# Attention scores of a two-FFN block: keys, queries and shifts as scaled fp16 parts, and the out product moved to the end of its loop body

## The chip, the cores and the metric

One Trainium2 chip, all 8 cores, each with the same program and no communication: a core gets the 2048 tokens rotated so that its own 256 come first, and returns those 256. The metric is the device time of the slowest core in microseconds (us).

## What is computed

```python
x = z                                              # (1, 2048, 128)
x = x + 0.5 * ffn(layernorm(x), w_gate, w_up, w_down)   # hidden 384, silu(gate) * up
x = x + attn(layernorm(x), ...)
x = x + 0.5 * ffn(layernorm(x), w_gate, w_up, w_down)
# attn: 16 heads of 64
q = z @ wq @ fcq_w + fcq_b                         # k and v alike
scores = einsum('bihd,bjhd->bhij', q, k) / sqrt(64)
out = einsum('bhij,bjhd->bihd', softmax(scores), v).reshape(b, n, 16 * 64)
return out @ fco_w + fco_b
```

## The kernel before

The five engines run programs written out by hand; semaphores tie them. **The head** (to about 60 us) does the first FFN over all 2048 tokens in four token blocks, the second norm, and folds the head weights: MH holds fcq times fck for pairs of heads, so that keys need only the 64 columns of z @ wk. Its order on each engine is one of the lists TENSOR_BEFORE, SCALAR_BEFORE, VECTOR_BEFORE and POOL_BEFORE. Step names: H0 i hidden chunks of the FFN, D0 i its output for token block i, T0/T1 i transposes, ln1 i statistics (VectorE) and factors (GpSimd) of the second norm, HP0 i the remainder of a hidden chunk that GpSimd splits off for D0 1 and D0 2, MH i folded weights, TQ 0 and K i, V i, qp i queries and keys and values, M i a maximum of a tile of scores, shift and nm the first block's shift. Steps with a PSUM bank take four banks in rotation, in the order of TENSOR_BEFORE, and a step waits until its bank's last user is done.

**The bodies.** There are 8 blocks (pairs of heads by 256 queries, 512 columns) of 8 steps; a step t is two tiles of 128 keys. The loop runs in double bodies of four steps: in TensorE's loop of line 1328, scores(t) to scores(t+3) (lines 1233 and 1234: two fp32r matmuls per tile, the second with the queries' rounding remainders and two rows of shift), products_hi of steps t-2 to t+1 (L1278, fp16), then products_lo_and_sums of the same four (L1302, L1305: four matmuls of 32 columns side by side, the 32-column group). Between them stand maxima of later blocks' scores (L1048, or L1056 as two 64-row halves side by side, a pair); the table `room` in units_behind says how many at which slot. Every second body has an out job (L1262, fp32): the finished block's product with fco.

Each score step has its PSUM pair: scores(t) waits for the second Exp of t-2. ScalarE runs two Exps per step (L702 to fp16 Ph, L712 to fp32 Pf), GpSimd subtracts (L540) to give the low part Pl, VectorE takes maxima (L833), computes shifts (shift_stage), copies sums (L959) and adds out products (L914). From step 52 on VectorE takes half of GpSimd's remainders. SP moves copies of K and queries to the other half of the partitions, and shifts and sums by DMA.

Of the kernel before, what the change touches and what calls it, by code (L numbers as in the profile page):

```python
# [23 lines left out]
P = 128  # L24
# [5 lines left out]
T_RANGE = 32768.0  # L30

# [34 lines left out]
SHIFT_STAGES = 6  # L66
# [11 lines left out]
def maxima(block, first, last):  # L78
# [12 lines left out]
    "H0 4", "wvT 0", "T0 2", "H0 5", "D0 0", "H0 6", "H0 7", "T0 3", "H0 8", "fkT 0", "wvS 0", "D0 1", "H0 9",  # L91
    "H0 10", "MH 0", "H0 11", "T1 0", "D0 2", "TQ 0", "V 0", "K 0", "qp 0", "D0 3", "MH 1", "T1 1", *maxima(0, 0, 2),
# [14 lines left out]
    "biases 0", "H0 4", "wvT 0", "T0 2", "H0 5", "D0 0", "H0 6", "H0 7", "ln1 0", "T0 3", "H0 8", "D0 1", "H0 9",  # L107
    "ln1 1", "H0 10", "D0 2", "H0 11", "ln1 2", "qp 0", "V 0", "K 0", "D0 3", "ln1 3", *maxima(0, 0, 3), "K 1",
# [4 lines left out]
    "ln0 0", "ln0 1", "ln0 2", "ln0 3", "HP0 3", "HP0 4", "HP0 5", "HP0 6", "ln1 0", "HP0 7", "HP0 8", "ln1 1",  # L113
# [5 lines left out]
           "rewarm", "xb", "shift")  # L119
# [74 lines left out]

UNIT_SLOTS = ("first scores", "second scores", "first product", "second product", "third scores", "third product",
# [3 lines left out]
def units_behind(cycle, what):  # L199
# [34 lines left out]
def build(nc, z, wq, wk, wv, fcq_w, fcq_b, fck_w, fck_b, fcv_w, fcv_b, fco_w, fco_b, w_gate, w_up, w_down,  # L234
          out):
    ctx = ExitStack()
    with ctx:
# [11 lines left out]
        K_below = sb("K_below", [P, SEQ], F32R)  # L249
# [52 lines left out]
        aback = sb("aback", [P, 1])  # L302
        GG = sb("GG", [P, HEADS * EMBED])
# [4 lines left out]
        KK = sb("KK", [P, SEQ], F32R)  # L308
        K1 = sb("K1", [P, SEQ], F32R)
# [54 lines left out]
        shift_chain = sem("shift_chain")  # L364
# [121 lines left out]
        def _(pool):  # L486
# [920 lines left out]
```

## Time and profile before

| | us |
|---|---|
| median of 3 runs (lowest to highest) | 234.57 (234.4 to 235.75) |
| the profiled execution | 235.57 |
| its span, slowest core (all cores) | 233.4 (231.4 to 233.4) |
| TensorE busy | 223.2 |
| ScalarE busy | 175.3 |
| GpSimd busy | 164.5 |
| VectorE busy | 155.5 |

Times of rows are microseconds from the start of the span. The end of a matmul is modelled and neighbours overlap, so start plus duration of one row is compared with that of the next. In a row, `out<-in` are names of the program, then the operand shapes; in brackets is idle time just before on that engine, and what ended it.

### The profile page before, as it was taken

Reading aid. Unit: us, or ns where it says so; the run is one execution under the profiler, and the core shown is the slowest. Engines: PE = TensorE matmul, PEld = TensorE weight load, DVE = VectorE, ACT = ScalarE, POOL = GpSimd, SP = SyncE. Lnnn points to the kernel's source line nnn. Section 1 sums busy time; section 2 is a strip of 40 time slices with the busy share of each in tenths; the row PEclk is TensorE's granted clock in tenths of the full one; section 3 lists DMA queues with packets and bytes.
Section 4 is the critical chain, followed back from the end, with each engine's and each line's share of the span. In section 5 each row is a group of like instructions: output and inputs, shape, how many; then the busy total and the mean of one; then the engine's idle time right before and its main releaser. Section 6 shows DMA issues by size and latency. Waiting matters only on the chain.

```text
span 233.4 us, 4368 instructions; the slowest of 8 cores (231.4 to 233.4 us)
## 1 busy us (share of the span) xinstructions
PE 223.2 (96%) x1538; PEld 142.3 (61%) x1538; DVE 155.5 (67%) x373; ACT 175.3 (75%) x252; POOL 164.5 (70%) x128
## 2 busy tenths in 40 slices
PE   7899999999999999999999999999999999999972
PEld 7757678677664656557555665655656564545662
DVE  0699786998686577748747865875776575535442
ACT  2489999877895978688497857959777797997320
POOL 6346752817799789897968969888896986776010
PEclk9999999999999999999999999999999999999999
DMA  5870003253100000000000000000000000000000
GB/s 140 208 185 1 1 3 67 55 120 83 40 3 0 0 3 1 1 3 2 1 3 0 1 5 0 1 5 0 0 3 1 0 1 3 1 2 3 0 0 25
DMA packets 15240, 5.67 MB, mean 24 GB/s; under 512 B 9241, under 2 KB 14514, under 8 KB 15218
## 3 DMA queue, kind: packets, MB, share of 16 engines
q1 hardware_dynamic: 14274, 4.79, 10.5%
q10 hardware_dynamic: 944, 0.59, 1.0%
q8 instruction: 13, 0.21, 0.4%
q14 instruction: 9, 0.07, 0.1%
HBM read 3.09 MB, written 0.13 MB: 14 GB/s over the span
## 4 chain that ended last, share of the span: by engine, by line
PE 87%; DVE 4%; DMA 2%; ACT 2%; issue 2%; POOL 1%; POOLq 0%; ACTq 0%; DVEq 0%
PE banks L1233 14%; PE banks L1234 12%; PE banks L1302 12%; PE banks L1278 11%; PE banks L1048 9%; PE banks L1056 5%; PE banks L1041 5%; PE banks L1121 3%; PE banks L1262 3%; PE banks L1020 3%; DMA X<-in_z 2%; PE banks L1145 2%; PE banks L1157 2%; PE banks L1173 1%; PE banks L1200 1%
## 5 line engine op out<-in xcount | busy, mean ns | idle before, releaser
L540 POOL TENSOR_TENSOR Pl<-work,Ph 128x1024 f16<-128x1024 f32 (+1 forms) x63 | 126.3, 2029 | 23.1 <-ACT work L712 22.8
L833 DVE TENSOR_REDUCE pm<-banks 128x1 f32<-128x512 f32 x128 | 84.9, 687 | 38.1 <-PE banks L1056 23.4
L702 ACT ACTIVATE Ph<-banks 128x1024 f16<-128x1024 f32 x64 | 66.3, 1036 | 25.6 <-PE banks L1234 25.4
L712 ACT ACTIVATE work<-banks 128x1024 f32<-128x1024 f32 x63 | 65.6, 1041 | 0.6 <-POOL Pl L540 0.5
L1233 PE MATMUL banks<-QQ,KK 128*128 128x512 f32 x128 | 54.7, 428 | 1.1 <-DVE QL L898 0.5
L1234 PE MATMUL banks<-QL,K 66*128 66x512 f32 x128 | 50.8, 397 | 0.0
L1278 PE MATMUL banks<-Ph,TT 128*128 128x512 f16 x128 | 38.1, 384 | 0.0
L1048 PE MATMUL banks<-KK,QQ 128*128 128x512 f32 x80 | 36.7, 476 | 0.0
L1233 PEld LDWEIGHTS banks<-QQ,KK 128*128 128x128 f32 x128 | 24.2, 189 | 12.8 <-issue 5.4
L1302 PE MATMUL banks<-Pl,TT 128*32 128x512 f16 x256 | 31.0, 381 | 0.0
L1305 PE MATMUL banks<-Pl,ones 128*32 128x512 f16 x128 | 30.9, 381 | 0.0
L1305 PE MATMUL banks<-Ph,ones 128*32 128x512 f16 x128 | 30.9, 381 | 0.0
L1234 PEld LDWEIGHTS banks<-QL,K 66*128 66x128 f32 x128 | 24.3, 190 | 4.1
L1302 PEld LDWEIGHTS banks<-Pl,TT 128*32 128x32 f16 x256 | 11.2, 96 | 15.3 <-issue 5.0
L1048 PEld LDWEIGHTS banks<-KK,QQ 128*128 128x128 f32 x80 | 15.4, 196 | 7.8 <-issue 1.6
L1278 PEld LDWEIGHTS banks<-Ph,TT 128*128 128x128 f16 x128 | 7.8, 98 | 16.9 <-issue 13.9
L953 DVE TENSOR_TENSOR Pl<-work,Ph 128x512 f16<-128x512 f32 x11 | 9.8, 894 | 8.7 <-ACT work L712 7.5
L1312 PE MATMUL banks<-ident 128*128 128x128 f32 x90 | 13.7, 311 | 1.5 <-POOL ident L492 1.5
L1312 PEld LDWEIGHTS banks<-ident 128*128 128x128 f32 x90 | 12.7, 223 | 2.0 <-POOL ident L492 1.5
L1056 PE MATMUL banks<-K_below,QQ 64*128 64x512 f32 x24 | 12.1, 503 | 0.3 <-DVE pm L833 0.3
L1056 PE MATMUL banks<-KK,QQ 64*128 64x512 f32 x24 | 12.2, 508 | 0.0
L516 POOL TENSOR_SCALAR var_eps<-meanvar 128x4 f32<-128x4 f32 (+1 forms) x9 | 2.0, 227 | 14.3 <-DVE meanvar L759 13.9
(146 smaller groups left out, 309.0 us busy)
## 6 DMA issues: line engine op xcount, KB each, us to landing
X<-in_z SPq DMA_DIRECT2D x4, 256.0 KB, 7.2
QQ<-QQ SPq DMA_DIRECT2D x16, 64.0 KB, 2.0
fo_u<-in_fco_w SPq DMA_DIRECT2D x1, 512.0 KB
K<-KK SPq DMA_DIRECT2D x4, 128.0 KB, 2.3
K_below<-KK SPq DMA_DIRECT2D x4, 128.0 KB, 2.3
QL<-shift_parts SPq DMA_DIRECT2D x28, 1.0 KB, 2.0
moved_sums<-fo_u SPq DMA_DIRECT2D x28, 1.0 KB, 2.0
fq<-in_fcq_w SPq DMA_DIRECT2D x1, 256.0 KB, 4.1
```

The lines of the kernel that those rows point to most:

```text
L540: nc.gpsimd.tensor_tensor(Pl[:, t % RING, part], Pf[:, t % 2, part], Ph[:, t % RING, part], ALU.subtract).then_inc(lo_ready, 1)
L702: nc.scalar.activation(Ph[:, t % RING, :].rearrange("p (k q) -> p k q", k=KPS), scores, ACT.Exp)
L712: nc.scalar.activation(Pf[:, t % 2, :].rearrange("p (k q) -> p k q", k=KPS), scores, ACT.Exp).then_inc(exp_done, 1)
L833: return nc.vector.reduce_max(pm[:, block_ % 2, tile, chunk:chunk + 1], full, AXX)
L1048: return nc.tensor.matmul(full, every(QQ, QB * block_ + first_of(tile)), KK[:, tokens(chunk)], start=True, stop=True)
L1056: return nc.tensor.matmul(full, every(QQ, QB * block_ + first_of(tile))[half(a), :], keys[half(a), tokens(chunk)], start=True, stop=True)
L1233: nc.tensor.matmul(S[t % 2][:, k, :], KK[:, keys], QQ[:, tokens(g)], start=True, stop=False)
L1234: last = nc.tensor.matmul(S[t % 2][:, k, :], K1[0:SCORE_ROWS, keys], QL[0:SCORE_ROWS, tokens(g)], start=False, stop=True)
L1278: nc.tensor.matmul(UB, TT[:, KPS * js + k, :, :].rearrange("p a d -> p (a d)"), Ph[:, s % RING, QB * k:QB * (k + 1)], start=js == 0 and k ...
L1302: nc.tensor.matmul(UB[rows, :], TT[:, KPS * js + k, 0, rows], lo, start=False, stop=final, skip_group_check=True)
L1305: last = nc.tensor.matmul(SUMB[32 * n:32 * (n + 1), :], ones16[:, :], part, start=first, stop=final)
L1312: nc.tensor.matmul(bank[:, 0:P], ident[:, :], ident[:, :], start=True, stop=True)
```

## The change

Keys, query parts and shift rows become fp16 (the tiles KK, K1, K_below, QQ, QL, shift_parts). So that they fit, keys and queries are scaled: VectorE takes the largest magnitudes of wk, wq, fck and folded fcq (tallest), TensorE transposes them, VectorE reduces them to four bounds (ranges), GpSimd works out three factors in seven operations, TensorE spreads them over the partitions (scales), VectorE takes reciprocals. K and TQ are scaled by them, and each Exp undoes it with a per-partition scale. The shift is divided by 32768 and split in two fp16 parts, against key rows that hold 32768. The out product goes from the middle of its body to its end, and that body's maxima are spread anew. Core of the diff:

```diff
-SHIFT_STAGES = 6
+SHIFT_STAGES = 7
 TENSOR_BEFORE: ... "T0 3", "H0 8", + "ranges 0", "fkT 0", ... "H0 11", + "scales 0", "T1 0", ...
 VECTOR_BEFORE: ... "D0 0", + "tallest 0", "H0 6", + "tallest 1", "H0 7", "ln1 0", "T0 3", "H0 8", + "ranges 0", "D0 1", ...
                    "H0 11", + "scales 0", "ln1 2", ...
 POOL_BEFORE:   ... "ln1 0", + "ranges 0", "HP0 7", "HP0 8", "ln1 1", ...
+def out_at_end(cycle):
+    return bool(products_due(cycle)) and cycle != LAST_DOUBLE
     room = {"second scores": len(units) > 8, "third product": len(units) > 9, "fourth scores": 0,
             "fourth product": 2, "remainders": 2}
+    if out_at_end(cycle):
+        room = {"fourth scores": len(units) > 8, "fourth product": 2, "remainders": 0}
-        KK = sb("KK", [P, SEQ], F32R)
+        KK = sb("KK", [P, SEQ], F16)
...
-        QQ = sb("QQ", [P, BLOCKS * QB], F32R)
+        QQ = sb("QQ", [P, BLOCKS * QB], F16)
...
+                elif what == "ranges":                               # GpSimd
+                    wait_emptied(pool, "ranges", 0)
+                    link(nc.gpsimd.tensor_scalar(safe_bounds[:, :], bounds[:, :], SMALLEST, None, ALU.max))
...
+                    nc.gpsimd.tensor_tensor(range_row[:, 2:3], range_row[:, 0:1], range_row[:, 1:2], ALU.mult
+                                            ).then_inc(ranges_ready, 1)
                 elif what == "TQ":                                   # ScalarE
-                    nc.scalar.copy(TQ[0:DK, :] ...
+                    act.wait_ge(scales_ready, 1)
+                    nc.scalar.activation(TQ[0:DK, :] ..., ACT.Copy, scale=scales[0:DK, 1:2])
-                nc.scalar.activation(Ph[:, t % RING, :]..., scores, ACT.Exp)
+                nc.scalar.activation(Ph[:, t % RING, :]..., scores, ACT.Exp, scale=scales[:, 2:3])
...
+                elif what == "tallest" and i == 0:                   # VectorE
+                    nc.vector.tensor_reduce(tallest[:, 0:2], w_in[:, 0:2, :], AXX, ALU.max, apply_absolute_value=True)
+                    dve.wait_ge(fc_in["fkT"], 16)
+                    nc.vector.tensor_reduce(tallest[0:DK, 2:3], fk[:, :], AXX, ALU.max, apply_absolute_value=True)
+                elif what == "tallest":
+                    nc.vector.tensor_reduce(tallest[:, 3:4], fqT[:, :, :].rearrange("p c d -> p (c d)"), ...
+                elif what == "scales":
+                    nc.vector.tensor_copy(scales[:, 2:3], full[:, 2:3])
+                    nc.vector.reciprocal(scales[:, 0:2], full[:, 0:2]).then_inc(free_of(what, i), 1)
+                    wait_emptied(dve, what, i)
+                    nc.vector.tensor_scalar(wk_scaled[:, :], w_in[:, 1, :], scales[:, 0:1], None, ALU.mult)
+                    nc.vector.tensor_copy(TQ[DK:DK + 1, :], scales[DK:DK + 1, 1:2].to_broadcast([1, OWN])
+                                          ).then_inc(scales_ready, 1)
...
+                    dve.wait_ge(shift_ready, 1)
+                    nc.vector.tensor_copy(first_shift[:, :, :], shift_parts[:, :, :]).then_inc(first_shift_ready, 1)
...
+                elif what == "ranges":                               # TensorE
+                    pe.wait_ge(tallest_ready, 1)
+                    for n in range(4):
+                        last = transpose(full[0:1, P * n:P * (n + 1)], tallest[:, n:n + 1])
+                elif what == "scales":
+                    pe.wait_ge(ranges_ready, 1)
+                    last = nc.tensor.matmul(full[:, 0:3], ones[0:1, :], range_row[:, :], start=True, stop=True)
                 elif what == "K":
-                    last = nc.tensor.matmul(full[0:DK, :], w_in[:, 1, :], X1T[:, own], start=True,
+                    pe.wait_ge(scales_ready, 1)
+                    last = nc.tensor.matmul(full[0:DK, :], wk_scaled[:, :], X1T[:, own], start=True,
...
                 products_hi(s + 2)
                 find_maxima(cycle, "third product")
-                for due in products_due(cycle):
-                    job(*due)
                 scores(t + 3)
...
                 find_maxima(cycle, "remainders")
+                for due in products_due(cycle):
+                    job(*due)
```

VectorE's loop moves its out job to the same place. What the change does to the order, at three places. VectorE in the head, from D0 0's residual (X) over the products H0 6 and H0 7 (Ph) to the first statistics of ln1 0; before:

```order
L864 SCALAR_TENSOR_TENSOR X<-banks,X 128x512 [waits gen_full1]
L788 SCALAR_TENSOR_TENSOR Ph<-banks,sg 128x512 [waits silu_ready,up_full]
L788 SCALAR_TENSOR_TENSOR Ph<-banks,sg 128x512 [waits h_lo_ready,silu_ready,up_full]
L756 BN_STATS stats<-X 128x6 [waits gen_free1]
L756 BN_STATS stats<-X 128x6 x3
```

The same stretch of VectorE after the change:

```order
L905 SCALAR_TENSOR_TENSOR X<-banks,X 128x512 [waits gen_full1]
L921 TENSOR_REDUCE tallest<-w_in 128x2 [waits watt_in,const_ready]
L923 TENSOR_REDUCE tallest<-fk 64x1 [waits fkT_in]
L827 SCALAR_TENSOR_TENSOR Ph<-banks,sg 128x512 [waits silu_ready,up_full]
L928 TENSOR_REDUCE tallest<-fqT 128x1 [waits gen_free2,gen_free1]
L827 SCALAR_TENSOR_TENSOR Ph<-banks,sg 128x512 [waits h_lo_ready,silu_ready,up_full]
L795 BN_STATS stats<-X 128x6 [waits gen_free1]
```

Two reductions stand ahead of H0 6 and one ahead of H0 7. GpSimd in the head, from the factors of ln1 0 to the remainders HP0 7 and HP0 8 (work); before:

```order
L515 TENSOR_SCALAR minus_mean<-meanvar 128x4 [waits stats_ready]
L516 TENSOR_SCALAR var_eps<-meanvar 128x4
L517 TENSOR_TENSOR rstd<-var_eps,minus_half 128x4 [waits pool_chain]
L520 TENSOR_TENSOR offset<-minus_mean,rstd 128x4 [waits pool_chain]
L531 TENSOR_TENSOR work<-Ph,work 128x512 [waits gen_full1,h_hi_ready] x2
```

The end of that stretch of GpSimd after the change:

```order
L542 TENSOR_TENSOR offset<-minus_mean,rstd 128x4 [waits pool_chain]
L586 TENSOR_SCALAR safe_bounds<-bounds 1x4 [waits gen_free3]
L587 TENSOR_SCALAR range_row<-safe_bounds 1x1 [waits pool_chain]
L588 TENSOR_SCALAR query_terms<-safe_bounds 1x1
L590 TENSOR_TENSOR query_terms<-safe_bounds 1x1
L592 TENSOR_TENSOR query_terms<-query_terms 1x1 [waits pool_chain]
L594 TENSOR_SCALAR range_row<-query_terms 1x1 [waits pool_chain]
L596 TENSOR_TENSOR range_row<-range_row 1x1 [waits pool_chain]
L553 TENSOR_TENSOR work<-Ph,work 128x512 [waits gen_full1,h_hi_ready] x2
```

The seven operations stand between ln1 0's factors and the two remainders. TensorE in a body with an out job, around scores(t+3); before:

```order
L1278 MATMUL banks<-Ph,TT 128x512 [waits exp_done]
L1278 MATMUL banks<-Ph,TT 128x512
L1262 MATMUL banks<-GG,fo_u 128x128 [waits u_copied,job_free]
L1262 MATMUL banks<-GG,fo_u 128x128 x3
L1233 MATMUL banks<-QQ,KK 128x512 [waits exp_done]
L1234 MATMUL banks<-QL,K 128x512
L1233 MATMUL banks<-QQ,KK 128x512
L1234 MATMUL banks<-QL,K 128x512
L1278 MATMUL banks<-Ph,TT 128x512 [waits exp_done]
```

The end of such a body and the start of the next, TensorE after the change (L1386 is the last of the 32-column group, L1314 and L1315 are scores):

```order
L1386 MATMUL banks<-Ph,ones 32x512
L1386 MATMUL banks<-Pl,ones 32x512
L1343 MATMUL banks<-GG,fo_u 128x128 [waits u_copied,job_free]
L1343 MATMUL banks<-GG,fo_u 128x128 x3
L1314 MATMUL banks<-QQ,KK 128x512 [waits exp_done]
L1315 MATMUL banks<-QL,K 128x512
```

The out product now stands between the group and the next body's scores, and no longer ahead of scores(t+3).

## Rows read from the trace of the kernel before

**Rows 1.** The page, part 1: busy time of each engine over the span.

```profile
PE 223.2 (96%) x1538; PEld 142.3 (61%) x1538; DVE 155.5 (67%) x373; ACT 175.3 (75%) x252; POOL 164.5 (70%) x128
```

**Rows 2.** Timeline of TensorE, a body without out: start, duration, line, operands.

```profile
115.39 0.51 PE L1233 MATMUL banks<-QQ,KK 128*128 128x512 f32 x1
115.73 0.40 PE L1234 MATMUL banks<-QL,K 66*128 66x512 f32 x1
...
120.46 0.52 PE L1233 MATMUL banks<-QQ,KK 128*128 128x512 f32 x1
...
122.07 0.51 PE L1056 MATMUL banks<-KK,QQ 64*128 64x512 f32 x1
...
122.51 0.39 PE L1302 MATMUL banks<-Pl,TT 128*32 128x512 f16 x2
...
124.35 0.51 PE L1056 MATMUL banks<-KK,QQ 64*128 64x512 f32 x1
...
124.79 0.51 PE L1233 MATMUL banks<-QQ,KK 128*128 128x512 f32 x1
```

**Rows 3.** Timeline of TensorE, fp16 matmuls of the FFN in the head.

```profile
24.53 0.38 PE L1041 MATMUL banks<-XT,w_t 128*128 128x512 f16 x1
24.75 0.38 PE L1041 MATMUL banks<-XTL,w_t 128*128 128x512 f16 x1
```

**Rows 4.** Timeline of TensorE, a body with out.

```profile
104.88 0.50 PE L1233 MATMUL banks<-QQ,KK 128*128 128x512 f32 x1
...
109.62 0.60 PE L1278 MATMUL banks<-Ph,TT 128*128 128x512 f16 x2
110.06 1.10 PE L1262 MATMUL banks<-GG,fo_u 128*128 128x128 f32 x8
110.91 0.48 PE L1233 MATMUL banks<-QQ,KK 128*128 128x512 f32 x1
```

**Rows 5.** Timeline of ScalarE, the Exps of t and t+1 in that body without out.

```profile
116.63 1.02 ACT L702 ACTIVATE Ph<-banks 128x1024 f16<-128x1024 f32 x1 [2.56 <-PE banks L1234]
...
119.36 1.04 ACT L712 ACTIVATE work<-banks 128x1024 f32<-128x1024 f32 x1
```

**Rows 6.** Groups by line and shape, ScalarE: busy, mean ns of one, idle before.

```profile
L723 ACT COPY fo_u<-banks 128x512 f32<-128x512 f32 x7 | 4.1, 586 | 2.8 <-PE banks L1305 2.8
...
L689 ACT ACTIVATE GG<-banks,aback 128x512 f32<-128x512 f32 x4 | 2.5, 684 | 0.5 <-PE banks L1200 0.5
```

**Rows 7.** Timeline of VectorE in the head: D0 0's residual, H0 6, H0 7.

```profile
22.57 0.69 DVE L864 SCALAR_TENSOR_TENSOR X<-banks,X 128x512 f32<-128x512 f32 x1 [0.19 <-PE banks L1121]
23.70 0.69 DVE L788 SCALAR_TENSOR_TENSOR Ph<-banks,sg 128x512 f32<-128x512 f32 x1 [0.44 <-ACT sg L608]
24.69 0.69 DVE L788 SCALAR_TENSOR_TENSOR Ph<-banks,sg 128x512 f32<-128x512 f32 x1 [0.30 <-ACT sg L608]
```

**Rows 8.** Timeline of GpSimd in the head: ln1 0's factors, HP0 7 and 8.

```profile
26.66 0.24 POOL L515 TENSOR_SCALAR minus_mean<-meanvar 128x4 f32<-128x4 f32 x1 [0.21 <-DVE meanvar L759]
26.96 0.23 POOL L516 TENSOR_SCALAR var_eps<-meanvar 128x4 f32<-128x4 f32 x1
...
28.54 2.27 POOL L531 TENSOR_TENSOR work<-Ph,work 128x512 f16<-128x512 f32 x2
```

**Rows 9.** Timeline of TensorE in the head: D0 2 and D0 3.

```profile
31.24 1.50 PE L1121 MATMUL banks<-w_down,work 128*128 128x128 f16 x24
...
35.82 2.84 PE L1121 MATMUL banks<-w_down_t,work 128*128 128x128 f32 x24
```

**Rows 10.** Timeline of VectorE at the head's end: its waits for TensorE.

```profile
53.39 2.00 DVE L833 TENSOR_REDUCE pm<-banks 128x1 f32<-128x512 f32 x3 [0.34 <-PE banks L1048]
55.83 0.69 DVE L833 TENSOR_REDUCE pm<-banks 128x1 f32<-128x512 f32 x1 [0.44 <-PE banks L1048]
...
59.63 0.68 DVE L898 CAST QL<-banks 2x512 fp32r<-2x512 f32 x1 [0.33 <-PE banks L1020]
```

**Rows 11.** Timeline of ScalarE, first and last Exps of the tail's last six steps.

```profile
203.24 1.02 ACT L702 ACTIVATE Ph<-banks 128x1024 f16<-128x1024 f32 x1 [0.53 <-PE banks L1234]
...
213.50 1.16 ACT L709 ACTIVATE work<-banks 128x512 f32<-128x512 f32 x2
```

More of the change, by code:

```diff
@@ L302, in build @@
         aback = sb("aback", [P, 1])
+        tallest = sb("tallest", [P, 4])
+        bounds = sb("bounds", [1, 4])
+        safe_bounds = sb("safe_bounds", [1, 4])
+        query_terms = sb("query_terms", [1, 3])
+        range_row = sb("range_row", [1, 3])
+        scales = sb("scales", [P, 3])
+        wk_scaled = sb("wk_scaled", [P, DK])
         GG = sb("GG", [P, HEADS * EMBED])
         bout = sb("bout", [P, EMBED])
-        KK = sb("KK", [P, SEQ], F32R)
-        K1 = sb("K1", [P, SEQ], F32R)
+        KK = sb("KK", [P, SEQ], F16)
+        K1 = sb("K1", [P, SEQ], F16)
         TT = sb("TT", [P, TILES, 2, DK], F16)
@@ L498, in _ @@
             fill(nc.gpsimd.memset(fkT[:, :, :], 0.0), 7)
+            fill(nc.gpsimd.memset(tallest[:, :], 0.0), 8)
             links = [0]
@@ L648, in around @@
                 elif what == "TQ":
-                    nc.scalar.copy(TQ[0:DK, :].rearrange("k (p u) -> k u p", u=OWN_TILES), take(
-                        act, what, i)[0:DK, 0:OWN].rearrange("k (u p) -> k u p", u=OWN_TILES)).then_inc(free_of(what, i), 1)
+                    act.wait_ge(scales_ready, 1)
+                    nc.scalar.activation(TQ[0:DK, :].rearrange("k (p u) -> k u p", u=OWN_TILES), take(
+                        act, what, i)[0:DK, 0:OWN].rearrange("k (u p) -> k u p", u=OWN_TILES), ACT.Copy,
+                                         scale=scales[0:DK, 1:2]).then_inc(free_of(what, i), 1)
                 elif what == "fkT":
@@ L701, in probabilities @@
                     wait_emptied(act, "D0", NTB - 1)
-                nc.scalar.activation(Ph[:, t % RING, :].rearrange("p (k q) -> p k q", k=KPS), scores, ACT.Exp)
+                nc.scalar.activation(Ph[:, t % RING, :].rearrange("p (k q) -> p k q", k=KPS), scores, ACT.Exp, scale=scales[:, 2:3])
                 if t >= 2:
@@ L824, in left_by_rounding @@
                 elif what == "K":
-                    to, full, hi = KK[DK:P, own], full[0:DK, :], KK[0:DK, own].bitcast(F32)
+                    to, full, hi = KK[DK:P, own], full[0:DK, :], KK[0:DK, own]
                 else:
@@ L995, in _ @@
                     unit_job(unit)
+                if out_at_end(cycle):
+                    for due in products_due(cycle):
+                        job(*due)
                 if block_ends(cycle + 1):
@@ L1341, in _ @@
                 find_maxima(cycle, "third product")
-                for due in products_due(cycle):
-                    job(*due)
                 scores(t + 3)
@@ L1350, in _ @@
                 find_maxima(cycle, "remainders")
+                for due in products_due(cycle):
+                    job(*due)
             t, g = 2 * LAST_DOUBLE, BLOCKS - 2
```

102 lines of the change are left out of this document (65 added, 37 removed).

## Prediction, before the changed kernel was run

> **What bounds the kernel now.** First the page's busy times: TensorE is busy for 96% of the span, and the next, ScalarE, for 75% [rows 1]. So time is won or lost where TensorE gets shorter or starts to wait. Matmuls overlap in the records, so I read cadence: the end (start plus duration) of one row against the end of the next. The timeline of a double body (four steps t to t+3) without an out product runs from score to score in 9.40 us, 115.39 to 124.79 [rows 2], one with an out product in 10.51 us (104.88 [rows 4] to 115.39 [rows 2]). Inside, three prices are to be read.
>
> A 512-column fp32r matmul ends 0.23 us after the one before (115.90, 116.13 [rows 2]); an fp16 one comes every 0.215 us [rows 3]. Where the array's tiling changes, more is paid: the score matmul after the pair of 64-row maxima ends 0.44 us after it (124.86, 125.30 [rows 2]), but the fp16 32-column group after such a pair only 0.32 us (122.58, 122.90 [rows 2]). So a change of tiling shows about 0.21 us extra into fp32r and 0.10 us into fp16; I read this as the weight load that nothing covers. The out product takes 0.94 us (110.22 to 111.16), and the score matmul behind it ends 0.23 us later [rows 4].
>
> The bound behind TensorE is ScalarE's chain. scores(t+3) may overwrite its banks only when the second Exp of t+1 has ended: it ends at 120.40 [rows 5], and the first matmul of t+3 at 120.98 [rows 2]. That is 0.58 us later, as tight as the wait gets. TensorE and ScalarE are therefore already level at this point of the body; in a body with out the out product covers it.
>
> **The change, part by part, against 235.57 us of the profiled execution** (span 233.4; the median of the runs is 234.57, 1.0 below).
>
> *Exp with a pointer scale.* Every Exp now takes its scale from scales[:, 2:3]. The nearest pair of rows: a plain 512-column copy takes 586 ns, the one ACTIVATE from PSUM with a pointer scale 684 ns [rows 6]. The Exps start every 0.91 us ((119.36 - 116.63)/3 [rows 5]); from below the pointer could cost nothing in a run, from above 0.10. I take 0.095, near the upper end because that row is the same engine, source and operand form: 1.00 us per Exp. The Trainium skill (ScalarE: Activation LUTs, What ACT_TABLE_LOAD costs) gives 93 ns for each pointer operand, and 186 ns + 0.833 ns a column, less 93 ns between neighbours, for the rest; by it the cadence would be 1.04 us rather than 1.00, and the sum 2 us higher. The rows' 0.91 without a pointer is already below the 0.946 of that rule, so I keep the rows.
>
> *fp16 parts in the bodies.* Each score and maxima matmul saves 0.02, each change of tiling into one of them 0.11. Counted from the end of the last matmul before a body, a body with out becomes: first score after a pair 0.32, three more 0.65, so Exp(t) starts at 1.00; the second Exp of t+1 starts three Exps later, at 4.00, and ends at 5.14; first matmul of t+3 0.55 later, 5.69; three more 0.65; two fp16 products 0.43; pair of maxima 0.32; 32-column group 0.32 + 7 x 0.217 = 1.84; out product 0.94 + 0.2 for the uncovered fp32 load = 1.14. Sum 10.07 against 10.51: -0.44. TensorE alone would reach t+3 at 0.11 + 25 x 0.215 = 5.5, so ScalarE ends last. A body without out starts behind the out product (no change of tiling): Exp(t) at 0.90, t+3 at 5.59, then 0.65 + 0.43 + 0.32 + 1.84 + 0.32 = 3.56: 9.15 against 9.40, -0.25. Without ScalarE's wait it would be 8.5.
>
> So moving out to the end uncovers the Exp wait in its body, which two more single maxima now fill, and saves a change of tiling or two. On VectorE the out job now holds back only the next body's first maximum, whose bank has one in reserve; GpSimd, busy for 70% of the span [rows 1], keeps its work in a body.
>
> Sums: four full bodies with out -1.75; the one with nine maxima -0.1, since VectorE ends last there; four without out -1.0; the two with nine maxima (-0.35, -0.45) -0.8; the first body, already ScalarE's, -0.15. The body with out 5 has only two maxima: nothing fills the wait, which was covered by out before, so it is about 9.75 (10.07 without the pair) against some 9.0 (10.51 less two singles and two pairs): +0.75. The tail from scores of the third last body on is one run of thirteen Exps, from 203.24 to the pair at 213.50 [rows 11]: 13 x 0.095 = 1.2, less about 0.45 for an earlier start and a wait inside: +0.75. The body before it: 0. **Bodies and tail: -2.3.**
>
> *The scale's chain in the head.* VectorE gets three maxima of 128, 1024 and 520 columns; by 0.66 us per 512, 2.00 for three [rows 10], some 2.0 us, 1.35 before H0 6 and 0.6 before H0 7. H0 6 and H0 7 waited 0.44 and 0.30 for ScalarE [rows 7], so everything behind is about 1.0 late: ln1 0 ends at 27.6, H0 8's product at 28.8, bounds at 29.4. On GpSimd ln1 0's factors then start at 27.7 instead of 26.66 and end near 29.6; seven small operations follow at 0.30 each (26.66 to 26.96 [rows 8]; less if the tensor-tensor ones are quicker), to 31.6. Queued behind them are HP0 7 and HP0 8, 2.27 together: from 28.54 [rows 8] to 31.6, ending at 33.85. D0 2 on TensorE needs HP0 8: 31.24 [rows 9] becomes 33.9. Then VectorE must do D0 2's residual, H0 11's product and the four scale operations before K 0 and ScalarE's TQ may go: scales at 37.3, qp 0 at 38.3, D0 3 at 38.9 instead of 35.82 [rows 9]: +3.0. It contains the four transposes and the little matmul (0.6), and D0 1, which now sits in T0 3's bank and waits for its XTL until 28.2; neither ends last.
>
> Behind that the head is level between TensorE and VectorE: VectorE waited 0.34, 0.44 and 0.33 for TensorE [rows 10], which the faster maxima can take back, but the shift and its copy have three more small operations (0.6). I take -0.4. From below the head is +1.3 (GpSimd's operations at half price, ln1 0 caught up), from above +3.6. **Head: +2.6.**
>
> *At nothing:* the DMAs of K, queries and shifts move half the bytes on the same queue in the same number, and nobody waits for them in the bodies; GpSimd's subtractions keep their columns; the c scale is one operand.
>
> Sum: 235.57 + 2.6 - 2.3 = 235.9 profiled, 234.9 against the median.
>
> **Rivals.**
> 1. *Faster: the pointer is free in a run of Exps, or the head's chain is hidden.* With Exps at 0.91 the bodies are TensorE's: 9.9 with out (0.3 of it VectorE) and 8.75 without, the body of out 5 +0.4, the tail -0.35: bodies and tail -5.5 instead of -2.3, 231.7. A head at +1.3 instead gives 233.6, both 230.4. For it: Exps overlap their neighbours. Against: [rows 6]. 0.28.
> 2. *Slower: the price of a new tiling is not the load.* If it stays 0.21 into fp16, a body with out loses 0.2 and one without 0.2 more, over thirteen bodies +2.6: 237.5. The Trainium skill (TensorEngine Tiling, Key Properties) says that changing the tiling mode drains the engine; by that rule the price would not hang on the type. The rows speak for the load: 0.32 into fp16 against 0.44 into fp32r, each right behind a pair [rows 2]. 0.10.
> 3. *Slower: VectorE ends last in bodies with out.* Ahead of the second half of their pair it now has two maxima left over, a copy, six maxima and eight shift operations: 8 x 0.66 + 0.7 + 8 x 0.2 = 7.6 us, if none overlaps; TensorE gets there after 6.75. It decides from about 6.8 on: +0.7 in each of five, 238.4. Back to back a maximum needs less than alone, which speaks against. 0.12.
>
> **How the numbers follow.** The forecast, within 1% of before, has 0.50; faster 0.28; slower 0.22. One per cent (2.3 us) is about what a measurement of this kernel can tell from no change. The likeliest case's own range is 233 to 237; the range reaches to rival 1 with a free pointer (231) and to rivals 2 and 3 (238).
>
> **What would show it.** Exps starting every 1.00 us (right) or 0.91; fp16 scores every 0.215; the first score after a pair at 0.32 or 0.43; the first matmul of t+3 following an Exp's end by 0.55 in bodies without out; D0 3 starting near 39; the second half of the pair in bodies with out late by more than 0.1 (rival 3). The forecast is wrong if qp 0 starts before 37, or if the Exp cadence is not 1.00.

## The result, and the profile after

The changed kernel takes **240.37 us** (median, 240.05 to 240.66) against 235.06 for the kernel before on the same chips: a ratio of 1.0241, interval [1.0216, 1.0266]. The forecast was 234.9 with a range of 231.0 to 238.3; the measured time lies above the range.

First the page of the profile after, to be read against [rows 1]: TensorE's share fell from 96% to 92% though its work shrank by only 4 us, so it waits somewhere. The row of the granted clock says where to look: the two slices from 78 to 90 us stand at 0.7 and 0.6.

```profile
PE 219.0 (92%) x1544; PEld 113.2 (47%) x1544; DVE 164.9 (69%) x397; ACT 185.5 (78%) x252; POOL 164.9 (69%) x136
...
PEclk9999999999999769999999999999999999999999
```

Next TensorE's timeline, a row from each place where the sum can be cut: the first score, and the first matmul of the 32-column group (Pl, TT) of the first two double bodies. First of the kernel before, then after.

```profile
60.57 0.47 PE L1233 MATMUL banks<-QQ,KK 128*128 128x512 f32 x1 [0.54 <-DVE QL L898]
71.82 0.39 PE L1302 MATMUL banks<-Pl,TT 128*32 128x512 f16 x2
82.20 0.39 PE L1302 MATMUL banks<-Pl,TT 128*32 128x512 f16 x2
```

```profile
63.90 0.38 PE L1314 MATMUL banks<-QQ,KK 128*128 128x512 f16 x1 [1.02 <-DVE QL L967]
74.90 0.39 PE L1383 MATMUL banks<-Pl,TT 128*32 128x512 f16 x2
91.14 0.39 PE L1383 MATMUL banks<-Pl,TT 128*32 128x512 f16 x2
```

The span grew by 5.3 us (233.4 to 238.7). Cut at these rows: up to the first score +3.33; to the first group -0.25; **from the first group to the second +5.86 (10.38 to 16.24)**; from there to the last group (before 82.20 to 216.15, after 91.14 to 222.80) -2.29; the rest -1.35, nearly all of it the landing of the last store (3.6 us from its issue to the span's end in the one execution, 2.3 in the other). Below, "first body" is the stretch from the first group to the second.

VectorE's timeline of that stretch shows the shift of block 1 (start, duration, line; the release of an idle stretch in brackets), GpSimd's the subtractions that ran meanwhile (2.1 us each; the first row holds two, the second row is the later one of them), TensorE's the two halves of a pair of maxima.

```profile
76.13 0.16 DVE L832 TENSOR_REDUCE shift<-tops 128x4 f32<-128x8 f32 x1
76.33 1.42 DVE L848 TENSOR_SCALAR shift_rest<-shift 128x4 f32<-128x4 f32 x1
77.66 2.16 DVE L849 TENSOR_SCALAR shift_parts<-shift 128x4 f16<-128x4 f32 x1
79.85 0.16 DVE L832 TENSOR_REDUCE shift_rest<-shift_parts 128x4 f32<-128x4 f16 x1
...
80.24 0.17 DVE L855 CAST shift_parts<-shift 128x4 f16<-128x4 f32 x1
```

```profile
75.58 4.22 POOL L562 TENSOR_TENSOR Pl<-work,Ph 128x1024 f16<-128x1024 f32 x2
...
77.67 2.13 POOL L562 TENSOR_TENSOR Pl<-work,Ph 128x1024 f16<-128x1024 f32 x1
```

```profile
76.75 0.39 PE L1128 MATMUL banks<-KK,QQ 64*128 64x512 f16 x1
81.06 0.60 PE L1128 MATMUL banks<-K_below,QQ 64*128 64x512 f16 x1 [3.92 <-DVE pm L874]
```

Operations on four elements, one of them 2.16 us long, end with GpSimd's subtractions: 77.75 with the one that ends near 77.7, 79.82 with the one that ends at 79.80. The cast at 80.24, when GpSimd has run dry, takes 0.17. VectorE's next maximum is late, so TensorE's second half waits 3.92 us for its bank. The same shift in the kernel before was six reductions of 0.16 each, 72.65 to 73.79, under GpSimd subtractions all the same; one of them, and the four subtractions around them:

```profile
73.25 0.16 DVE L806 TENSOR_REDUCE shift<-shift 128x4 fp32r<-128x4 f32 x1
...
68.08 8.44 POOL L540 TENSOR_TENSOR Pl<-work,Ph 128x1024 f16<-128x1024 f32 x4
```

And then TensorE's clock falls, as the table by stretches shows (busy us and number of matmuls of PE first; the third number from the right is the granted clock):

```profile
78.00:80.00 2.00, 0.00 (x0) 0.00 (x0) 1.97 (x2) 0.00 (x0) 1.79 (x1) 1.00 0.00 0
80.00:82.00 2.00, 0.94 (x3) 0.23 (x3) 1.83 (x6) 0.00 (x0) 0.00 (x0) 0.64 0.04 0
82.00:84.00 2.00, 2.00 (x6) 0.76 (x5) 0.44 (x2) 0.48 (x1) 0.00 (x0) 0.50 0.12 1
84.00:86.00 2.00, 2.00 (x6) 0.76 (x5) 0.64 (x1) 1.99 (x3) 0.28 (x1) 0.50 0.00 0
86.00:88.00 2.00, 2.00 (x8) 0.75 (x6) 1.33 (x2) 1.78 (x2) 1.99 (x2) 0.66 0.00 0
```

At 0.50 (1.2 GHz) six matmuls fall into 2 us, where at full speed it is eleven (rows of the run with TensorE kept busy, below).

The rest of the forecast can be read off four more places. The 32-column group ends 0.31 behind the pair, and now the score matmul ends 0.32 behind one (113.27 against 112.95, all of 0.38 to 0.39), where [rows 2] had 0.44; scores come every 0.22. The Exps start 1.00 to 1.01 apart, where [rows 5] had 0.91. In bodies without out the first matmul of t+3 waits 0.1 to 0.24 us for the Exp of t+1 and ends 0.45 behind it (0.55 in the forecast); in bodies with out TensorE does not wait there, though the forecast had ScalarE end last in both. In the head D0 2 (33.90) and D0 3 (39.50) answer to [rows 9]; ahead of D0 3 the V product waits 0.95 for VectorE's reciprocal.

```profile
110.79 0.39 PE L1128 MATMUL banks<-K_below,QQ 64*128 64x512 f16 x1
111.10 0.39 PE L1383 MATMUL banks<-Pl,TT 128*32 128x512 f16 x2
...
112.95 0.39 PE L1128 MATMUL banks<-K_below,QQ 64*128 64x512 f16 x1
113.27 0.39 PE L1314 MATMUL banks<-QQ,KK 128*128 128x512 f16 x1
113.50 0.38 PE L1315 MATMUL banks<-QL,K 66*128 66x512 f16 x1
```

```profile
64.97 1.11 ACT L741 ACTIVATE Ph<-banks,scales 128x1024 f16<-128x1024 f32 x1 [0.88 <-PE banks L1315]
65.98 1.11 ACT L751 ACTIVATE work<-banks,scales 128x1024 f32<-128x1024 f32 x1
```

```profile
33.90 1.50 PE L1193 MATMUL banks<-w_down,work 128*128 128x128 f16 x24
...
36.92 1.10 PE L1238 MATMUL banks<-wv_scaled,X1T 128*128 128x64 f32 x8 [0.95 <-DVE scales L938]
...
38.96 0.70 PE L1254 MATMUL banks<-TQ,MH 65*128 65x256 f32 x2
39.50 2.84 PE L1193 MATMUL banks<-w_down_t,work 128*128 128x128 f32 x24
```

### The profile page after: what moved, and what is told of

It reads as the page before. It is cut to its first block, busy times and chain, and to the rows that moved or that the text cites. A ratio compares the mean times of both kernels' runs of the same rounds, so it can differ in the third digit from the quotient of the medians.

```text
span 238.7 us, 4412 instructions; the slowest of 8 cores (236.6 to 238.7 us)
## 1 busy us (share of the span) xinstructions
PE 219.0 (92%) x1544; PEld 113.2 (47%) x1544; DVE 164.9 (69%) x397; ACT 185.5 (78%) x252; POOL 164.9 (69%) x136
## 4 chain that ended last, share of the span: by engine, by line
PE 57%; DVE 15%; ACT 11%; issue 9%; DMA 3%; SPq 3%; POOLq 0%; DVEq 0%; POOL 0%; ACTq 0%
PE banks L1383 10%; DVE pm L874 7%; PE banks L1314 7%; PE banks L1315 6%; PE banks L1359 6%; ACT Ph L741 5%; PE banks L1120 5%; ACT work L751 4%; PE banks L1343 4%; PE banks L1193 3%; DMA fq<-in_fcq_w 3%; PE banks L1128 3%; PE banks L1113 3%; PE banks L1092 2%; PE banks L1226 2%
## 5 line engine op out<-in xcount | busy, mean ns | idle before, releaser
L741 ACT ACTIVATE Ph<-banks,scales 128x1024 f16<-128x1024 f32 x64 | 72.3, 1130 | 23.3 <-PE banks L1315 23.3
L751 ACT ACTIVATE work<-banks,scales 128x1024 f32<-128x1024 f32 x63 | 71.4, 1133 | 0.8 <-POOL Pl L562 0.8
L1314 PE MATMUL banks<-QQ,KK 128*128 128x512 f16 x128 | 49.7, 388 | 4.3 <-ACT work L751 3.0
L1315 PE MATMUL banks<-QL,K 66*128 66x512 f16 x128 | 49.7, 388 | 0.0
L1120 PE MATMUL banks<-KK,QQ 128*128 128x512 f16 x90 | 33.7, 389 | 1.1 <-DVE pm L874 0.5
L1386 PE MATMUL banks<-Ph,ones 128*32 128x512 f16 x128 | 30.9, 381 | 0.0
L1386 PE MATMUL banks<-Pl,ones 128*32 128x512 f16 x128 | 30.9, 381 | 0.0
L1314 PEld LDWEIGHTS banks<-QQ,KK 128*128 128x128 f16 x128 | 12.7, 100 | 25.4 <-ACT work L751 9.4
L1315 PEld LDWEIGHTS banks<-QL,K 66*128 66x128 f16 x128 | 12.7, 99 | 11.7 <-issue 0.8
L1120 PEld LDWEIGHTS banks<-KK,QQ 128*128 128x128 f16 x90 | 9.1, 102 | 16.9 <-DVE pm L874 8.4
L983 DVE SCALAR_TENSOR_TENSOR X<-banks,rsum,X 128x128 f32<-128x128 f32 x32 | 9.8, 346 | 10.1 <-PE banks L1343 9.8
L1128 PE MATMUL banks<-K_below,QQ 64*128 64x512 f16 x19 | 7.6, 399 | 4.0 <-DVE pm L874 3.9
```

The source lines that it names most:

```text
L741: nc.scalar.activation(Ph[:, t % RING, :].rearrange("p (k q) -> p k q", k=KPS), scores, ACT.Exp, scale=scales[:, 2:3])
L751: nc.scalar.activation(Pf[:, t % 2, :].rearrange("p (k q) -> p k q", k=KPS), scores, ACT.Exp, scale=scales[:, 2:3]).then_inc(exp_done, 1)
L1120: return nc.tensor.matmul(full, every(QQ, QB * block_ + first_of(tile)), KK[:, tokens(chunk)], start=True, stop=True)
L1128: return nc.tensor.matmul(full, every(QQ, QB * block_ + first_of(tile))[half(a), :], keys[half(a), tokens(chunk)], start=True, stop=True)
L1314: nc.tensor.matmul(S[t % 2][:, k, :], KK[:, keys], QQ[:, tokens(g)], start=True, stop=False)
L1315: last = nc.tensor.matmul(S[t % 2][:, k, :], K1[0:SCORE_ROWS, keys], QL[0:SCORE_ROWS, tokens(g)], start=False, stop=True)
```

## The experiments

Theory A: a scaling, copy or cast from SBUF to SBUF on VectorE cannot run while a GpSimd instruction runs; it ends when that ends. Below, such an operation is called held, and its extra time the hold. Theory B: the first body is long for another reason. All ratios are to the kernel before on the same chip.

### The three operations without the hold

The second scaling becomes a reduction over one element, the cast too, and the remaining scaling is issued in its form that also gives a running maximum.

```diff
-nc.vector.tensor_scalar(shift_rest[:, :, 0], shift[:, :], 1.0 / SHIFT_UNIT, None, ALU.mult)
-done = nc.vector.tensor_scalar(shift_parts[:, 0, :], shift[:, :], 1.0 / SHIFT_UNIT, None, ALU.mult)
+done = nc.vector.tensor_scalar(shift_rest[:, :, 0], shift[:, :], 1.0 / SHIFT_UNIT, None, ALU.mult,
+                               ALU.max, accum_out=shift_top[:, :])
 elif stage == 4:
+done = nc.vector.tensor_reduce(shift_parts[:, 0, :], shift_rest[:, :, 0:1], AXX, ALU.max)
...
-done = nc.vector.tensor_copy(shift_parts[:, 1, :], shift[:, :])
+done = nc.vector.tensor_reduce(shift_parts[:, 1, :], shift[:, :].unsqueeze(2), AXX, ALU.max)
```

> The changed kernel, with the three operations of the shift that took up to 2.16 us (two scalings and a cast, SBUF to SBUF on VectorE) written otherwise: one scaling that also gives a running maximum, and two reductions of one element in place of the second scaling and the cast; a shift has eight steps instead of seven. Theory A (such an operation does not start while a GpSimd subtraction of 2.1 us runs, and ends with it): all steps of the shift then take 0.25 us or less at any place, the first body (first remainder product to the next one's) goes from 16.24 us back to 10.2 to 10.6, TensorE's clock stays at full speed from 77 to 88 us, and the time is 234.0 to 235.5, level with the kernel before. Theory B (the first body is long for another reason: the longer chain of the shift as such, the faster matmuls, the slower Exps): the first body stays above 14 us and the time at 239 or more.

Measured: **234.11 us, ratio 0.9959 [0.9941, 0.9977]**; first body 10.33 (75.14 to 85.47). The scaling's line over its eight uses (minimum, median, maximum ns), then two stretches by engine:

```profile
L849 DVE TENSOR_SCALAR_CACHE_REDUCE shift_rest<-shift x8: 157/158/159, 60.7 to 188.7; 128x4 f32<-128x4 f32 x8
```

```profile
78.00:80.00 2.00, 1.85 (x8) 0.79 (x9) 1.52 (x4) 0.45 (x1) 2.00 (x1) 1.00 0.10 1
...
82.00:84.00 2.00, 1.90 (x10) 0.69 (x9) 1.54 (x3) 2.00 (x3) 2.00 (x2) 1.00 0.00 0
```

No operation is held, the clock stays at full speed, and 6.3 us are back. The chain is a step longer than the changed kernel's, so its length was not the cause. Theory B falls.

### The hold put into the kernel before

```diff
-done = nc.vector.tensor_reduce(shift[:, :, 1].bitcast(F32R), shift[:, :, 0:1], AXX, ALU.max, negate=True)
+done = nc.vector.tensor_scalar(shift[:, :, 1].bitcast(F32R), shift[:, :, 0], -1.0, None, ALU.mult)
...
-done = nc.vector.tensor_reduce(shift_parts[:, 0, :].bitcast(F32R), shift[:, :, 0:1], AXX, ALU.max)
+done = nc.vector.tensor_scalar(shift_parts[:, 0, :].bitcast(F32R), shift[:, :, 0], 1.0, None, ALU.mult)
...
-done = total(shift_parts[:, 1, :], shift[:, :, :])
+done = total(shift_low[:, :], shift[:, :, :])
+elif stage == 6:
+done = nc.vector.tensor_copy(shift_parts[:, 1, :], shift_low[:, :])
```

> The kernel before, with three steps of its shift written as the changed kernel writes them: two scalings and a copy in place of reductions, seven steps instead of six, nothing else changed. Theory A: the last of the shift's operations for block 1 wait for GpSimd's subtractions in the first body, 3 to 5 us together; the first body goes from 10.38 to 14 to 16.5 us, with a stretch at half clock behind it, and the time is 238.5 to 241.5 (+4 to +6). Theory B: one small step more in eight shifts, off TensorE's path: 235 to 235.7, no difference that can be told.

Measured: **256.99 us, 1.0939 [1.0903, 1.0976]**; the first body 16.46, as forecast, but four times the forecast loss in all. Here the hold strikes in every block behind the first: the two scalings' lines have medians of 1.78 and 2.08 us.

```profile
L807 DVE TENSOR_SCALAR shift<-shift x8: 370/1784/1966, 57.3 to 211.4; 128x4 fp32r<-128x4 f32 x8
L812 DVE TENSOR_SCALAR shift_parts<-shift x8: 170/2080/2102, 57.7 to 212.5; 128x4 fp32r<-128x4 f32 x8
```

So the reductions in which the kernel before writes its shift are worth 22 us to it. The expected loss was that of the first body alone; later bodies pay too here (the third 15.10 us where 9.60 stood, each of the next eight 1.1 to 2.0 us more), while in the changed kernel only the first body is long. The changed kernel's second scaling shows why:

```profile
L849 DVE TENSOR_SCALAR shift_parts<-shift x8: 156/157/2161, 60.7 to 196.1; 128x4 f16<-128x4 f32 x8
```

So Theory A is too strict as it stands. The second scaling follows the first with no wait between, and in seven of its eight uses it took 0.16 us, although the record of GpSimd's next subtraction begins before it ends; only for block 1 did it wait for that subtraction, on all eight cores alike. In the run above the second scaling is a step of its own that waits for the first and stands behind other work, so a subtraction is already running when it starts, and it is held in seven blocks of eight (1.6 to 2.1 us). This is read from the rows and was not tested by itself, and why it lost to GpSimd for block 1 stays open. Nor does every hold cost: for block 7 the first scaling and the cast took 1.36 and 1.60 us, and the bodies there stayed at 8.84 and 9.55, as without the hold.

### One operation held, and GpSimd's work in halves

The kernel without the hold, with the first scaling put back as it was:

```diff
-done = nc.vector.tensor_scalar(shift_rest[:, :, 0], shift[:, :], 1.0 / SHIFT_UNIT, None, ALU.mult,
-                               ALU.max, accum_out=shift_top[:, :])
+done = nc.vector.tensor_scalar(shift_rest[:, :, 0], shift[:, :], 1.0 / SHIFT_UNIT, None, ALU.mult)
```

> The kernel of the run with no held operation, with one plain scaling put back (the first of the three operations that were rewritten); the other two stay reductions. Theory A: in the first body that one waits for the end of the GpSimd subtraction that runs, 0.5 to 1.6 us; TensorE is idle for less than 2 us, the clock stays at full speed, the first body is 10.8 to 12 us instead of 10.33 (all three held: 16.24), the time 234.5 to 236. Theory B (it is not the wait, but a count or the form of the steps): the first body stays at 10.3 and the time at 234.1.

Measured: 238.27 us, 1.0136 [1.0115, 1.0157], above what Theory A gave. The cores tell why. TensorE's second half waits about as long on core 0 as on core 3, but on core 3 the clock falls behind it. Each core's second half, then its stretch from 82 us; core 0 first.

```profile
79.43 0.39 PE L1130 MATMUL banks<-K_below,QQ 64*128 64x512 f16 x1 [2.03 <-DVE pm L876]
...
82.00:84.00 2.00, 2.00 (x11) 0.92 (x10) 1.86 (x3) 2.00 (x3) 0.97 (x1) 1.00 0.01 0
```

```profile
80.42 0.39 PE L1130 MATMUL banks<-K_below,QQ 64*128 64x512 f16 x1 [1.81 <-DVE pm L876]
...
82.00:84.00 2.00, 2.00 (x6) 0.68 (x5) 0.69 (x1) 2.00 (x3) 0.00 (x0) 0.50 0.08 1
```

Core 0's first body is 11.58 us, 1.25 over the 10.33 without a hold: the hold alone. Core 3's is 12.75. Core 6 is like core 0; on the other six the clock fell (idle 1.74 to 2.02 us, first bodies of 12.7 to 13.0). Cores 1, 2, 3 and 5 lost the clock at 64 to 68 us as well, which made their way from the first score to the first group 12.27 us instead of 11.00; why there, in this run alone, was not settled.

In the changed kernel, each 128x1024 subtraction of GpSimd was cut in two:

```diff
-part = slice(0, QB if t in SHARED else KPS * QB)
-nc.gpsimd.tensor_tensor(Pl[:, t % RING, part], ..., ALU.subtract).then_inc(lo_ready, 1)
+for k in range(1 if t in SHARED else KPS):
+    part = slice(QB * k, QB * (k + 1))
+    last = nc.gpsimd.tensor_tensor(Pl[:, t % RING, part], ..., ALU.subtract)
+last.then_inc(lo_ready, 1)
```

> The changed kernel with each of GpSimd's subtractions of 128x1024 elements (2.1 us) issued as two of 128x512 (1.1 us each); VectorE's operations are untouched. Theory A (a scaling or cast waits for the end of the one GpSimd instruction that runs): none of the shift's operations takes more than 1.3 us instead of up to 2.16, the three in the first body together 2 to 3.3 us instead of 5.2, the first body 12.5 to 14.5 us, the time 237.5 to 239.5. If GpSimd held for as long as it has work to do, however it is cut (theory G): the three stay at 4.5 us or more and the time at 240 or more.

Measured: 240.59 us, 1.0213 [1.0177, 1.025]. The durations are Theory A's, none over 1.2 us; the time is not. (The 5.2 us of the expectation adds the longest of each; in the changed kernel's first body the three took 3.75.)

```profile
76.60 1.00 DVE L850 TENSOR_SCALAR shift_rest<-shift 128x4 f32<-128x4 f32 x1
77.51 1.19 DVE L851 TENSOR_SCALAR shift_parts<-shift 128x4 f16<-128x4 f32 x1
...
79.12 0.69 DVE L857 CAST shift_parts<-shift 128x4 f16<-128x4 f32 x1
```

The hold is one GpSimd instruction long, not as long as GpSimd has work. But over 0.16 each the three still cost 2.40 us instead of 3.26 (the changed kernel: 1.42 and 2.16, less two of 0.16), the clock fell all the same (0.50 from 80 to 86 us), and the first body only went to 15.29. Most of what it gained was lost later: there every second stretch from group to group takes 9.64 us, against 9.49 in the changed kernel, and the cast takes 0.79 instead of 0.65. Of the first body's 4.96 us over 10.33, 2.56 are not the hold; in the changed kernel 5.91 - 3.26 = 2.65 are not. That is the clock, if TensorE's idle stretch is its cause.

### TensorE kept busy through the hold

```diff
 for rows, due in enumerate(found):
+    if (cycle, slot, rows) == (1, "remainders", 1):
+        pe.wait_ge(exp_done, 5)
+        for _ in range(16):
+            nc.tensor.matmul(S[0][:, 0, :], KK[:, 0:P], QQ[:, tokens(0)], start=True, stop=True)
     job(*due, rows=rows)
```

> The changed kernel, all three operations held as there, with 16 matmuls of 512 columns that no one reads (into a scores bank that is free then) put in TensorE's queue just where it waits for VectorE in the first body: 16 x 0.215 = 3.4 us of the 3.9 it was idle. Theory K (of the 5.9 us that the first body lost, 3.26 are the held operations themselves, 1.42 + 2.16 less two of 0.16, and the remaining 2.65 are matmuls at 1.2 GHz behind the idle stretch): the clock stays at full speed from 78 to 88 us, the first body is 13.4 to 14.0 us instead of 16.24, the time 237.4 to 238.3. Theory L (the clock falls for another reason, or the loss is all in the held operations): the body stays at 16 us or more and the time at 240 or more.

Measured: **237.84 us, 1.0119 [1.0087, 1.0151]**, with the holds unchanged (1.41 and 2.17 us), the clock at 1.00 throughout and a first body of 13.48:

```profile
78.00:80.00 2.00, 2.00 (x11) 0.94 (x10) 1.97 (x2) 0.00 (x0) 1.85 (x1) 1.00 0.00 0
...
82.00:84.00 2.00, 2.00 (x11) 0.88 (x9) 1.12 (x3) 1.48 (x2) 0.00 (x0) 1.00 0.12 1
```

Theory K holds: of the first body's loss 3.2 us are held operations (13.48 against 10.33) and 2.8 the clock that fell behind TensorE's idle stretch (16.24 against 13.48). That is the slowest core. All eight cores of this run have 13.47 to 13.49, while the changed kernel's first bodies go from 14.82 to 16.37: the hold costs every core the same, the clock 1.3 to 2.9 us from core to core.

### The terms of the sum, one by one

The output product alone, moved in the kernel before; then put back in the kernel without the hold:

```diff
 # kernel before: with the changed kernel's rooms for the maxima
-for due in products_due(cycle):      # behind "third product"
-    job(*due)
 find_maxima(cycle, "remainders")
+for due in products_due(cycle):
+    job(*due)
```

> The kernel before, with the output product alone moved behind the 32-column group at its body's end and the maxima dealt out as in the changed kernel. Theory A (a change of tiling has a price of its own, about 0.4 us): bodies with the output product lose one change, 10.52 to about 10.1, in five of them: 232.5 to 233.5. Theory C (ScalarE's chain of Exps sets the body whatever TensorE does): the pair of a body with and one without stays at 19.9 us and the time at 234.5 to 235.5.

> The kernel of the run with no held operation, with the output product put back into the middle of its body and the maxima dealt out as before: the change without its second half. Theory A (the forecast's tiling term, -0.44 us for each of five bodies, is the move's own): 236 to 236.5. Theory C (both places cost the same, since the change of tiling is paid wherever the 32-column group ends, or ScalarE's Exps set the pair of bodies): a pair stays at 19.2 to 19.4 us and the time at 233.8 to 234.6.

Measured: 235.66 us, 1.002 [0.9998, 1.0042], and 235.28 us, 1.002 [1.0002, 1.0037]. In fp32r the move is worth nothing: a pair of bodies goes from 19.92 to 19.85 us. In 16 bits it is worth 1.4 us by the ratios (1.002 against 0.9959) and 0.6 by the traces (142.17 to 141.56 from the first group to the last), between the two theories: a pair 19.42 to 19.27, a loss of 0.81 at the body of out 5 and the one behind it (9.06 + 8.52 to 8.84 + 9.55), the rest in the early bodies with nine maxima. So of the pair's gain 0.15 is the move's and 0.50 the 16-bit matmuls', what the pointer in the Exps costs already taken off.

The Exps' scale from a column, in the kernel before:

```diff
-scores, ACT.Exp)
+scores, ACT.Exp, scale=ones[:, 0:1])
```

> The kernel before, with the scale of every Exp read from a column of ones instead of an immediate 1.0; nothing else changed. Theory A (the pointer costs 0.09 us in each Exp, also in a run of them, and the Exps set the bodies): 2 x 4 Exps in a double body, 0.7 us where ScalarE sets it; the bodies without the output product go from 9.40 to about 9.85, those with it stay near 10.52 since TensorE has slack for it there, the tail from the third last body on +1.0: 237.5 to 239.5. Theory D (the pointer is hidden in a run of Exps): 234.5 to 235.5.

Measured: 237.38 us, 1.0101 [1.0073, 1.013]. The groups of the two Exp lines (busy us, mean ns), which stood at 1036 and 1041 ns:

```profile
L703 ACT ACTIVATE Ph<-banks,ones 128x1024 f16<-128x1024 f32 x64 | 72.3, 1130 | 20.9 <-PE banks L1235 20.9
L713 ACT ACTIVATE work<-banks,ones 128x1024 f32<-128x1024 f32 x63 | 71.4, 1133 | 0.6 <-POOL Pl L540 0.6
```

0.092 to 0.094 us for each Exp, near the 0.098 of [rows 6], and it is paid in a run: Theory D falls; the 237.38 lies just under Theory A's 237.5. The same taken away, from a kernel without the hold and with constant scales:

```diff
-"tallest 0", "H0 6", "tallest 1", ..., "ranges 0", ...
+"scales 0", "H0 6", ...                      # one scaling of the key weights by 32
...
-ACT.Exp, scale=scales[:, 2:3])              # second run only
+ACT.Exp, scale=1.0 / (KEY_SCALE * QUERY_SCALE))
```

> The kernel of the run with no held operation, with scales written in as constants (32, 256 and 1/8192, about what the chain works out of these inputs): the three maxima over the weights, the transposes, the maximum of the row, GpSimd's seven operations, the product that spreads the row and the reciprocal are left out; the Exps still read their scale from a column. Theory A (the chain of the scales stands on the head's path): the first score moves from about 63.9 to 60.3 to 61.2 us, the time is 230.3 to 231.5. Theory H (TensorE and VectorE are level in the head, and most of the chain is hidden): 232.8 to 234.

> The kernel with constant scales, and the scale of every Exp an immediate too. Theory A (the pointer's 0.095 us in an Exp sets the bodies, and with 16-bit scores TensorE has less to do): a pair of bodies 18.5 to 19.0 us instead of 19.27, the tail 1.0 shorter, 226.5 to 228.8. Theory D (with 16-bit scores TensorE is the bound again, the pointer hidden): as the run with constant scales, within 0.5 us.

Measured: 230.72 us, 0.9816 [0.9797, 0.9835], and **227.63 us, 0.9687 [0.9663, 0.971]**. The chain of the scales costs 3.4 us (0.9959 to 0.9816): the first score is at 60.29 instead of 64.13. Of these 3.84 us 0.57 are there before D0 0 starts, ahead of the chain; from there to the first score it is 40.55 us instead of 43.82. The pointer costs another 3.1; the pair goes from 19.27 to 18.91. Its Exps start 0.92 apart:

```profile
113.59 1.02 ACT L744 ACTIVATE Ph<-banks 128x1024 f16<-128x1024 f32 x1 [2.57 <-PE banks L1319]
114.51 1.02 ACT L754 ACTIVATE work<-banks 128x1024 f32<-128x1024 f32 x1
```

These two fit these inputs only. For a version that keeps the scales' chain, two orders were mended on top of the kernel without the hold: VectorE takes up the scales ahead of D0 2, and out 5 stays in the middle of its body.

```diff
-"H0 10", "D0 2", "H0 11", "scales 0", "ln1 2",
+"H0 10", "scales 0", "D0 2", "H0 11", "ln1 2",
```

```diff
-return bool(products_due(cycle)) and cycle != LAST_DOUBLE
+return bool(products_due(cycle)) and len(units_of_double(cycle)) > 2
...
```

> The kernel of the run with no held operation, and VectorE's step that takes up the scales moved from behind the last hidden chunk to ahead of the last but one block of the first layer (D0 2), where VectorE waits 1.57 us for TensorE. Theory A (the V product's 0.95 us of idle is for that step): the idle ahead of V 0 is gone, the first score 0.8 to 1.2 us earlier, the time 232.8 to 233.5. Theory H (the head is held by something else behind it): 233.8 to 234.3.

> As the run before, and the output product of block 5, whose body has only two maxima, back in the middle of its body. By the forecast's term for that body (+0.75) and by the two runs with the product at the end and in the middle (8.84 + 9.55 us against 9.06 + 8.52 for the last two double bodies): 0.7 to 0.8 us less than the run before, 232.0 to 232.8. If the wait only moves on: level with it.

Measured: 233.44 us, 0.9919 [0.9893, 0.9944], and 233.12 us, **0.9904 [0.9878, 0.993]** with both. The V product no longer waits and the first score comes 0.77 earlier (63.36 against 64.13). The second edit shows in the trace (9.07 + 8.51 instead of 8.84 + 9.54, -0.80) but in the times by 0.3, within the intervals, and the time stays above the expected 232.0 to 232.8. This version beats both kernels: 0.96% under the kernel before and, by the two ratios, 3.3% under the changed one.

## Why the prediction was wrong, step by step

**The step that failed** is "the first body, already ScalarE's, -0.15", and beneath it the price of the shift: "three more small operations (0.6)" in the head, "eight shift operations ... 8 x 0.2" in rival 3. All were priced as reductions of 0.16 to 0.2. Three of them are scalings and casts, and under a GpSimd subtraction they took 1.42 and 2.16 us. The first body got 5.86 us longer instead of 0.15 shorter: 3.2 held, 2.8 clock. The clock had no term in the sum at all.

In the kernel after, the groups of VectorE by shape show it: three means of 0.4 to 0.66 us for four elements beside a reduction of sixteen elements in 0.16.

```profile
L855 DVE CAST shift_parts<-shift 128x4 f16<-128x4 f32 x8 | 5.3, 662 | 0.1
L848 DVE TENSOR_SCALAR shift_rest<-shift 128x4 f32<-128x4 f32 x8 | 5.1, 642 | 0.3
L849 DVE TENSOR_SCALAR shift_parts<-shift 128x4 f16<-128x4 f32 x8 | 3.3, 408 | 0.0
L837 DVE TENSOR_REDUCE tops<-pm 128x4 f32<-128x16 f32 x8 | 1.3, 164 | 0.1
```

Something of it could have been seen ahead. The trace of before had a sign of the same family: VectorE's own subtraction in the tail, one shape, 0.69 us by its median and 1.66 at most. Its three long ones (1.53, 1.66 and 1.12 us) are the three that start while a GpSimd subtraction runs, and each ends 0.54 to 0.55 us behind that.

```profile
L953 DVE TENSOR_TENSOR Pl<-work,Ph x11: 681/693/1655, 192.1 to 214.7; 128x512 f16<-128x512 f32 x11
```

The Trainium skill (SBUF — State Buffer, Who interferes with whom) states what the runs show: VectorE and GpSimd share a pair of ports that one instruction holds to its end; copies, casts and scalings can take it, a reduction never does on this chip, nor does the scaling that writes out its accumulator, and an operation with two SBUF inputs meets a GpSimd instruction that reads SBUF. The trace agrees: 2.16, 0.16, 0.158 and 1.66 us. The forecast weighed other pages and left out the one that spoke against this change.

**The head, +2.6.** Measured +3.33 to the first score on the slowest cores; 0.20 of it is there when D0 0 starts (19.69 and 19.89), ahead of the change, and from D0 0 to the first score it is +3.1 on every core (40.9 to 44.0). The path was the one described, and close: HP0 7 and 8 behind GpSimd's seven operations (31.47, forecast 31.6), D0 2 at 33.90 (33.9), qp 0 at 38.96 (38.3), D0 3 at 39.50 (38.9). The 0.6 that was missed arises between D0 2 and qp 0, where the V product waits 0.95 us for a bank that the scales' step holds; the run with the earlier step took that away (-0.77). Behind D0 3 the head gained 0.35 (24.75 to 24.40), forecast 0.4. The chain as a whole is worth 3.3 to 3.4 us, not 3.0.

**Bodies and tail, -2.3.** Without the first body -2.54 in the trace (-0.25 and -2.29), forecast -2.15. A pair of bodies gained 0.55 (19.92 to 19.37), and 0.65 without the hold; forecast 0.69. The Exps' cadence (1.00 forecast, 1.00 to 1.01 measured), the fp16 cadence, 0.32 into a score and the 0.75 lost at out 5 (0.8) all held. What the working credited to the place of the output product is mostly the 16-bit matmuls': the move alone in the kernel before gave nothing, and with 16 bits 0.15 a pair.

**The rivals.** The pointer in a run of Exps is not free; its price of 3.2 (5.5 less 2.3) measured 3.1. A score behind a pair ends 0.32 later, not 0.43, so the second rival fell. The third was nearest: VectorE late at the second half of a pair. It looked at the bodies with out, where the half is late by 0.1 only, and at eight cheap operations; it happened in the first body, with dear ones.

With the hold taken away the sum came out: 234.11 measured, 234.9 forecast. That is luck in part, since two smaller errors then cancel: in its trace the head is +2.9 from D0 0 on (forecast +2.6), bodies and tail -3.0 (-2.3). What put the forecast out is the one term of the first body, wrong by 6.0 us.

## What to carry to other kernels

A small VectorE operation has no price of its own while GpSimd works: write chains that others wait for in forms that are not held (here reductions), and when a change turns a reduction into a copy, cast or scaling, price it at the length of the GpSimd instruction beside it wherever something waits for it. Look at the longest of a group, not its mean; and where TensorE is left idle, add the matmuls that run at half the clock behind it, here nearly as much as the wait.

## What was not expected of the hardware

- Four elements took up to 2.16 us on VectorE, ending with GpSimd's instruction; in the first body two in a row waited for one GpSimd instruction each, elsewhere the second of the two went ahead in 0.16. With GpSimd's instructions cut to 1.16 us none took more than 1.2.
- The same scaling with an accumulator took 0.157 to 0.159 us in all eight places, plus 0.08 for the accumulator's read.
- TensorE's clock went from 1.00 to 0.50 behind an idle stretch of 3.92 us on the slowest core. Behind one held operation it fell on six cores (idle 1.74 to 2.02 us) and not on two (2.03 us on both): in the same run the hold of 1.25 us cost its length on the two, and holds of 1.0 to 1.25 us cost 2.4 to 2.6 us on the others.
